# A graph-attention kernel whose norms take their reciprocal roots on VectorE in eleven instructions instead of fifteen

### What does this kernel compute?

```python
def _layernorm(x, axis=-1, eps=1e-05):
    m = jnp.mean(x, axis=axis, keepdims=True)
    v = jnp.var(x, axis=axis, keepdims=True)
    return (x - m) / jnp.sqrt(v + eps)

h = jnp.maximum(_layernorm(x, axis=-1), 0.0)
x = x + _L0_gnn_ref(adj, h, ...)     # max over up to 25 neighbours' rows, then relu([h, agg] @ W + b)
h = jnp.maximum(_layernorm(x, axis=-1), 0.0)
x = x + _L1_gnn_ref(h, adj, ...)     # 8 heads of masked attention over the graph,
                                     # norm (ln1), feed-forward 128-512-128, norm (ln2)
```

### What was edited?

The guess is made in one instruction, from the bits of v + EPS times -0.5, instead of a shift and a product; the copy of the variance that is halved is gone. Three Newton steps (nine instructions) become one step of the third order (four instructions) and one Newton step (three), both without their constant factors. What is left in slice 2 is -1024/27 times the root, so the last two products carry -27/1024 and 27/1024; the last one becomes a scalar_tensor_tensor. The first instruction is now followed by a wait.

```diff
                 def inverse_roots(w, tiles=(0, T)):
                     k = slice(*tiles)
                     mean, v, w = mv[:, k, 0], mv[:, k, 1], w[:, :, k]
-                    ch.step(nc.vector.tensor_scalar(w[:, 0, :], v, EPS, None, ALU.add))
-                    ch.link(nc.vector.tensor_scalar(w[:, 1, :], v, EPS, 0.5, ALU.add, ALU.mult))
-                    ch.link(nc.vector.tensor_scalar(w[:, 3, :].bitcast(i32), w[:, 0, :].bitcast(i32), 1, None,
-                                                    ALU.logical_shift_right))
-                    ch.link(nc.vector.tensor_scalar(w[:, 2, :].bitcast(i32), w[:, 3, :].bitcast(i32), -1.0, MAGIC,
+
+                    def turn_in(scalar, src, out):
+                        ch.link(nc.vector.scalar_tensor_tensor(out=w[:, out, :], in0=w[:, 3, :], scalar=scalar, in1=w[:, src, :],
+                                                               op0=ALU.add, op1=ALU.mult))
+
+                    def squared_by_variance():
+                        ch.link(nc.vector.tensor_tensor(w[:, 3, :], w[:, 2, :], w[:, 2, :], ALU.mult))
+                        ch.link(nc.vector.tensor_tensor(w[:, 3, :], w[:, 3, :], w[:, 0, :], ALU.mult))
+
+                    ch.link(nc.vector.tensor_scalar(w[:, 0, :], v, EPS, None, ALU.add))
+                    ch.link(nc.vector.tensor_scalar(w[:, 2, :].bitcast(i32), w[:, 0, :].bitcast(i32), -0.5, MAGIC,
                                                     ALU.mult, ALU.add))
-                    for _ in range(3):
-
-                        ch.link(nc.vector.tensor_tensor(w[:, 3, :], w[:, 2, :], w[:, 2, :], ALU.mult))
-                        ch.link(nc.vector.tensor_tensor(w[:, 3, :], w[:, 3, :], w[:, 1, :], ALU.mult))
-                        ch.link(nc.vector.scalar_tensor_tensor(out=w[:, 2, :], in0=w[:, 3, :], scalar=1.5, in1=w[:, 2, :],
-                                                               op0=ALU.subtract, op1=ALU.mult))
-                    ch.step(nc.vector.tensor_scalar(w[:, 4, :], w[:, 2, :], -1.0, None, ALU.mult))
-                    return nc.vector.tensor_tensor(w[:, 3, :], mean, w[:, 2, :], ALU.mult)
+                    squared_by_variance()
+                    turn_in(-10.0 / 3.0, 3, 3)
+                    turn_in(5.0, 2, 2)
+                    squared_by_variance()
+                    turn_in(-64.0 / 3.0, 2, 2)
+                    ch.step(nc.vector.tensor_scalar(w[:, 4, :], w[:, 2, :], -27.0 / 1024.0, None, ALU.mult))
+                    return nc.vector.scalar_tensor_tensor(out=w[:, 3, :], in0=w[:, 2, :], scalar=27.0 / 1024.0, in1=mean,
+                                                          op0=ALU.mult, op1=ALU.mult)
```

### Where does the old version spend its time?

The page is one execution under the profiler, slowest core; times in us unless marked ns, Lnnn a source line. Parts: engine busy times, 40 slices in busy tenths (PEclk is TensorE's granted clock), DMA queues, the critical chain, the costliest instruction groups (busy, mean ns, idle before and its releaser), DMA issues.

```text
span 1251.6 us, 28391 instructions
## 1 busy us (share of the span) xinstructions
PE 1022.8 (82%) x10526; PEld 381.5 (30%) x10526; DVE 838.7 (67%) x3110; ACT 797.7 (64%) x1014; POOL 737.4 (59%) x741
## 2 busy tenths in 40 slices
PE   0136687588995879999999999999999999999774
PEld 0022331133321323243333333433343334333222
DVE  8866887758878576888788878887365525232424
ACT  1221257567863667788778877887768766875541
POOL 4776677557777777777777777777777620000000
PEclk9996789899998889999999999999999999999996
DMA  6533335516342524352436243522242210000000
GB/s 190 166 70 106 95 102 159 147 36 137 97 119 64 154 78 131 100 137 76 130 100 137 77 132 103 136 76 77 57 86 66 68 44 26 17 4 10 10 2 16
DMA packets 95154, 110.73 MB, mean 88 GB/s; under 512 B 17080, under 2 KB 75968, under 8 KB 94976
## 3 DMA queue, kind: packets, MB, share of 16 engines
q1 hardware_dynamic: 68352, 62.67, 16.5%
q0 software_dynamic: 22816, 44.61, 15.4%
q10 hardware_dynamic: 3808, 1.19, 0.4%
HBM read 91.10 MB, written 12.85 MB: 83 GB/s over the span
## 4 chain that ended last, share of the span: by engine, by line
PE 59%; ACT 14%; DVE 11%; POOL 6%; issue 6%; DMA 2%; DVEq 0%; SPq 0%; POOLq 0%
PE sc L1674 20%; ACT probs L1473 13%; PE cb L1694 11%; PE sc L1678 7%; PE m L1737 4%; PE m L1745 4%; POOL nb_low L715 3%; POOL nb_low L693 2%; PE m L1581 2%; PE m L1604 2%; PE sc L1716 2%; DVE cand L828 1%; PE m L1724 1%; PE m L1767 1%; PE m L1768 1%
## 5 line engine op out<-in xcount | busy, mean ns | idle before, releaser
L1473 ACT ACTIVATE probs<-sc 128x1024 f32<-128x1024 f32 x512 | 496.5, 1022 | 252.4 <-PE sc L1678 249.4
L693 POOL DMA_INDIRECT nb_low<-h_rows,lsorted x474 | 468.7, 989 | 173.0 <-issue 129.4
L1694 PE MATMUL cb<-probs,va 128*17 128x512 f32 x2048 | 271.6, 602 | 3.8 <-ACT probs L1473 3.4
L1674 PE MATMUL sc<-q_near,k_g 32*128 32x512 f32 x1024 | 147.4, 645 | 31.9 <-ACT probs L1473 28.8
L1674 PE MATMUL sc<-q_far,k_g 32*128 32x512 f32 x1024 | 150.5, 658 | 21.4 <-ACT probs L1473 21.0
L1014 DVE TENSOR_REDUCE agg<-nb_low 128x128 f32<-128x1024 f32 (+10 forms) x58 | 96.4, 1662 | 56.5 <-DMA nb_low<-h_rows,lsorted 30.5
L1678 PE MATMUL sc<-barred,negident 32*32 32x512 bf16 x4096 | 112.1, 388 | 0.0
L828 DVE MAX8 cand<-keys 128x8 f16<-128x128 f16 x512 | 105.3, 278 | 2.2
L715 POOL DMA_INDIRECT nb_low<-h_rows,first_lists x80 | 79.9, 999 | 41.4 <-issue 22.8
L1465 ACT ACTIVATE barred<-m 128x512 bf16<-128x512 f32 x128 | 73.4, 610 | 41.7 <-PE m L1609 41.7
L1678 PEld LDWEIGHTS sc<-barred,negident 32*32 32x32 bf16 x4096 | 35.2, 88 | 198.5 <-issue 198.5
(11 more groups left out here) (181 smaller groups left out, 1426.2 us busy)
## 6 DMA issues: line engine op xcount, KB each, us to landing
adj_t<-in_adj_dram SPq DMA_DIRECT2D x64, 512.0 KB
nb_low<-h_rows,lsorted POOLq DMA_INDIRECT x474, 2.8
xh<-in_x_dram SPq DMA_DIRECT2D x8, 512.0 KB
h_rows<-xh SPq DMA_DIRECT2D x8, 512.0 KB
hl<-h_rows SPq DMA_DIRECT2D x8, 512.0 KB
x<-in_x_dram SPq DMA_DIRECT2D x16, 256.0 KB
out_dram<-h2T SPq DMA_DIRECT2D x16, 256.0 KB, 2.5
ag<-pooled_rows SPq DMA_DIRECT2D x7, 512.0 KB
```

The costliest lines, as they stand in the source:

```text
L693: pool.indirect_dma_start(out=dst, out_offset=None, in_=h_rows[0:(f + 1) * (N + 1), :], in_offset=bass.IndirectOffsetOnAxis(ap=lsorted[:, ...
L1473: nc.scalar.activation(probs[:, i % 2, 2 * pair:2 * pair + 2, :], sc[:, 2 * pair:2 * pair + 2, :], ACT.Exp, scale=SCALE).then_inc(s_probs, 1)
L1674: nc.tensor.matmul(sc[:, a, :], k[part, :], q[part, :], start=True, stop=False)
L1694: last = nc.tensor.matmul(cb[a * SPAN:a * SPAN + VW, :], va[:, u % 2, a, kt, :], probs[:, i % 2, a, :], start=(kt == 0), stop=(kt == T - 1))
```

### What were the times without the change?

| | kernel before |
|---|---|
| time, median of 3 | 1251.53 us (1248.22 to 1252.4) |
| the profiled execution's own time | 1253.36 us |
| its span | 1251.6 us |
| busy: PE / DVE / ACT / POOL | 1022.8 / 838.7 / 797.7 / 737.4 us |
| chain that ended last: PE / ACT / DVE / POOL / issue / DMA | 59% / 14% / 11% / 6% / 6% / 2% |
| mean granted TensorE clock | 0.952 of full speed |

### What was expected?

Attention work on TensorE and ScalarE bounds the middle; the chain passes through VectorE's calls at both ends. Five calls at 0.68 us (3.4) plus four at half (1.4) save 4.8 us, giving 1246.8 us, range 1242.5 to 1250.5.

### Did it help?

About level: a run takes 0.42% less time than it did.

The kernel with eleven instructions took 1245.74 us (median of 12, 1242.38 to 1247.66) against 1249.95 us for the kernel before (median of 12 beside it). The ratio is 0.9958, 95% interval 0.9948 to 0.9969: faster by 0.42%, or 5.2 us of 1250, with 3.9 to 6.5 us as its interval. This ratio is not that of the two medians, which lie 4.2 us apart (the means lie 5.2 us apart).

What follows compares the result with a forecast made beforehand.

Steps and rivals of the forecast that it cites:

- the six calls of the front: Calls on the chain in the first 460 us, from 8.2 to 372 us: 1.4 + 1.4 = 2.8 us saved.
- What a call costs: Each call on the chain: three linked instructions go, 0.60 us, plus an overlapped halved copy, 0.08 us: 0.68 us saved.
- The middle gives nothing: About 490 to 1205 us: only TensorE's and ScalarE's attention work is on the chain, so most calls can give nothing.
- The last three calls: Calls at 1213.7, 1225.6 and 1243.4 us: nothing else is close, so each saves the full 0.68 us.
- The first two calls: Calls at 8.2 and 142.4 us: nothing else is close, so each saves the full 0.68 us.
- The four calls between, at 259 to 372 us: Gathers, GpSimd's pacing and attention steps run nearly level there, so counted half: 4 x 0.68 / 2 = 1.4 us.
- The way to the other side: First slots: VectorE's earlier work shifts gathers together or worsens a TensorE wait, about 1256 us; chance of slower 0.05.

### Why was the prediction right?

The prediction was 1246.8 us, 4.8 us faster, with 1242.5 to 1250.5 us as its range; measured were 1245.74 us and 5.2 us (3.9 to 6.5). The main cause is the one it named: only the calls of `inverse_roots` at the two ends of the kernel set its time, up to nine of 41 (nine in the trace of before), six in the first 460 us and three in the last 45, and each became about 0.68 us shorter. With only the first 11 calls changed the kernel was 5.3 us faster (3.4 to 7.1), with only the last three changed 2.0 us (0.1 to 4.0), and in the middle, where 27 of the calls lie, the trace did not get shorter at all.

That the total came so near is in part luck. The prediction gave the six calls of the front 2.8 us, which lies below the interval of the 5.3 us, so that part was sized too small. And the two ends changed one by one add up to 7.3 us where both together gave 5.2 us, so the intervals are wide or the savings do not simply add.

**What a call costs.** The prediction took 0.20 us for a linked step (an instruction and the wait for it) and 0.08 us for the overlapped one, so 0.68 us for what goes. The call went from 2.73 to 2.06 us at the start and from 2.72 to 2.04 us at the end. The new last product, a scalar_tensor_tensor, took 154 ns on 4 columns where the old one took 157, so it was no dearer, as assumed. (On 8 columns its mean is 286 ns only through one instruction of 3.08 us at 504.8 us, off the chain; the trace of before has three such of 2.92 to 2.95 us in the middle, on another line of the function.)

**The middle gives nothing.** The prediction said that from about 490 to 1205 us TensorE and ScalarE alone set the pace. With the 27 calls of the middle changed alone, the trace has 786.8 us from the 11th to the 39th call, before the change 786.7 us, and slots of 124.23 us both times. By time this kernel was still 1.6 us faster (0.3 to 2.9), which is not explained. VectorE's slack there is real but thin: twelve further linked instructions a call, 12 us a slot in the slots with five calls, lengthened such a slot by 8.8 us and made the kernel 32 us slower. It had been expected to cost 1 us at most, which was wrong.

**The last three calls.** They were put at 3 x 0.68 = 2.0 us. The stretch from the first of them to the end went from 38.4 us (mean of six traces with fifteen instructions there) to 36.35 us (mean of two with eleven), 2.0 us, and with these calls changed alone the kernel was 2.0 us faster (0.1 to 4.0).

**The first two calls.** They were put at 2 x 0.68 = 1.4 us, free of anything close. Up to the start of the 5th call, three traces with eleven instructions in the first calls have 256.7 us on average, five with fifteen 257.9 us: 1.2 us. But the five, the same program up to there, spread over 2.9 us, from 256.5 to 259.4. So this term is not contradicted, and it is not shown either.

**The four calls between, at 259 to 372 us.** The prediction counted them at half, 1.4 us, since gathers and GpSimd's pacing run nearly level there. The level is as it said: in the trace of after the chain passes by the two calls at 363 and 366 us and runs through GpSimd's gathers, and in two traces with fifteen instructions in the whole front it passes them by as well. Yet this is the term that was too small. From the start of the 5th call to that of the 11th, the four traces with fifteen instructions in all of the front have 167.4 to 167.9 us, the two with eleven in all of it 164.0 and 164.2 us: 3.5 us, more even than the full 4 x 0.68 = 2.7 us.

**What it left out: TensorE's clock.** The largest single part of the surplus in these traces stands in one place. While VectorE works through the call at 259 us, TensorE stops for ScalarE, which waits for VectorE. With fifteen instructions in the front this stop was 2.50 to 2.78 us, and in all four such traces the granted clock then fell to 0.50, the lower level of 1.2 GHz, under the linear layer's matmuls (0.63 us for a pair instead of 0.39). With eleven in this call it was 1.89 us in three traces, and the clock stayed at 1.00. The two calls then start 14.8 to 14.9 us apart instead of 16.9 to 17.1: 2.2 us for a call that is 0.68 us shorter. Of these the kept clock is some 1.5 us: with all of the first 11 calls changed but this one, the clock was kept and the two starts were 15.4 us apart. The Trainium skill, page "TensorE: Matmul & The Clock Gate", section "What's actually happening", has an idle TensorE go back to the 1.2 GHz level; four traces here agree, in that the fall to 0.50 followed a stop. A stop alone does not settle it, though: with all the other calls of the front changed but this one, the stop was 2.50 us, as long as in the trace of before, and the clock held. The gain is one of the stretch, not surely of the kernel: with that call changed alone the stretch was as short, yet the kernel was only 0.4 us faster (-1.5 to 2.3), and the trace had lost the time again by 427 us. Which of the front's calls pass their saving to the end, one by one, stays open. So does how much of the front's 5.3 us is time saved on VectorE and how much a luckier place of TensorE's stops: no kernel kept the eleven instructions and gave their 0.68 us back as idle time.

**The way to the other side.** That the earlier work would shift the gathers into each other, for 1256 us, did not happen: with the change the largest of 12 times was 1247.66 us.

The sum of the stretches, 1.2 + 3.5 + 2.0 = 6.7 us, is a little above the interval of the measured 5.2 us; the first term has a spread of 2.9 us, and most stretches rest on two traces of the new kind.

### What carries over to other kernels?

Before shortening a small serial function, count which of its calls stand on the chain that sets the end and multiply the saving of one call by that number, not by all calls: here nine of 41, 6.1 us by that count of 28 us of VectorE's time, and 5.2 us measured. Where columns are few, the count of dependent instructions is nearly the whole cost (0.20 us each here, on 4 columns as on 8), so a step of higher order that takes four instructions in place of two steps that take six pays. Where such a call holds up TensorE, look at how long TensorE stands still behind it and at its clock after the stop: that turned 0.68 us into 2.2 us in the stretch here, though not clearly in the time of the kernel.

### What did the runs show of the hardware?

The granted clock can hang on very little: stops of 2.50 us ahead of the same matmul were followed by a fall in one trace and by none in another. In the two traces with all first 11 calls changed the mean granted clock between 30 and 60 us was 0.58 and 0.59, in the traces with fifteen in these calls 1.00; TensorE is little busy then (4 of 30 us) and not on the chain, and the third call started at 142.7 and 141.2 us against 142.4 to 143.5, so this cost nothing that shows. It need not come from the change: with all but the 5th of these calls changed, the page shows the high level in those slices again. And executions of the kernel before differ in the same way: 12 of the 48 beside the experiments have a mean granted clock of 0.930 to 0.937, the others 0.946 to 0.958, and the times of the 12, 1248.30 to 1255.85 us, are spread like those of the others (1247.54 to 1255.54 us). In which stretch those 12 had the lower clock is not on record.

```profile
30.00:60.00 30.00, 4.12 (x78) 3.08 (x76) 26.90 (x101) 8.90 (x10) 22.99 (x24) 0.58 0.56 172
```

That line is of after (window, its length, busy us and count of PE, PEld, DVE, ACT and POOL, granted clock, DMA share, GB/s).
